# Where the sign levels of a block quantizer are summed, and in which order ScalarE makes them

### What is the reference?

```python
_GRID = [0.0, 0.5, 1.0, 1.5, 2.0, 3.0, 4.0, 6.0]
_MID = [0.25, 0.75, 1.25, 1.75, 2.5, 3.5, 5.0]

def fp4_quant_dequant(x):
    xb = x.reshape(shape[:-1] + (shape[-1] // 16, 16))
    scale = jnp.maximum(jnp.max(jnp.abs(xb), axis=-1, keepdims=True) / 6.0, 1e-12)
    xn = xb / scale
    idx = jnp.searchsorted(_MID, jnp.abs(xn))
    return (_GRID[idx] * jnp.sign(xn) * scale).reshape(shape)

gate = fp4_linear(xn, w_gate)          # I = 2816, H = 1024
y = fp4_linear(xn, w_up)
h = jax.nn.silu(gate) * y
out = x + attention(xn) + fp4_linear(h, w_down)
```

### What was edited?

In the token and down stages GpSimd's three adds are gone, and `_q_post` adds s1, s2 and 2·s3 on VectorE in three operations, where it had one that added u. In the weight stage GpSimd keeps its adds. In all three stages the sign of v is made last, not second, and waits alone for the sign product of the piece before; the level signs wait only until s1, s2, s3 are free. VectorE's post part starts on s3 and waits for the sign only before the product. The buffers uA and uD go, and maskU is declared in another place.

```diff
-def _q_scal(scal, v_ap, a2_ap, sgn_ap, s1_ap, s2_ap, s3_ap, qbias, ss):
+def _q_scal(scal, v_ap, a2_ap, sgn_ap, s1_ap, s2_ap, s3_ap, qbias, ss,
+            s_wait=None, sgn_wait=None, s3_wait=None):
     ss.inc(scal.activation(a2_ap, v_ap, AF.Square))
-    ss.inc(scal.activation(sgn_ap, v_ap, AF.Sign))
     scal.wait_ge(ss.h, ss.v)
+    if s_wait is not None:
+        scal.wait_ge(s_wait[0], s_wait[1])
     ss.inc(scal.activation(s1_ap, a2_ap, AF.Sign, bias=qbias[:, 0:1]))
     ss.inc(scal.activation(s2_ap, a2_ap, AF.Sign, bias=qbias[:, 1:2]))
+    if s3_wait is not None:
+        scal.wait_ge(s3_wait[0], s3_wait[1])
     ss.inc(scal.activation(s3_ap, a2_ap, AF.Sign, bias=qbias[:, 2:3]))
+    if sgn_wait is not None:
+        scal.wait_ge(sgn_wait[0], sgn_wait[1])
+    ss.inc(scal.activation(sgn_ap, v_ap, AF.Sign))
...
@@ _q_post
-    vec.wait_ge(sv.h, sv.v)
-    sv.inc(vec.scalar_tensor_tensor(L[:, 0:n], u[:, 0:n], 0.0, L[:, 0:n], ALU.add, ALU.add))
+    if u is not None:
+        vec.wait_ge(sv.h, sv.v)
+        sv.inc(vec.scalar_tensor_tensor(L[:, 0:n], u[:, 0:n], 0.0, L[:, 0:n], ALU.add, ALU.add))
+    else:
+        s1, s2, s3 = s123
+        vec.wait_ge(sv.h, sv.v)
+        sv.inc(vec.scalar_tensor_tensor(L[:, 0:n], s1[:, 0:n], 0.0, L[:, 0:n], ALU.add, ALU.add))
+        vec.wait_ge(sv.h, sv.v)
+        sv.inc(vec.scalar_tensor_tensor(L[:, 0:n], s2[:, 0:n], 0.0, L[:, 0:n], ALU.add, ALU.add))
+        vec.wait_ge(sv.h, sv.v)
+        sv.inc(vec.scalar_tensor_tensor(L[:, 0:n], s3[:, 0:n], 2.0, L[:, 0:n], ALU.mult, ALU.add))
     vec.wait_ge(sv.h, sv.v)
+    if sgn_wait is not None:
+        vec.wait_ge(sgn_wait[0], sgn_wait[1])
     sv.inc(vec.tensor_mul(L[:, 0:n], L[:, 0:n], sgn[:, 0:n]))
...
@@ weight stage, ScalarE
                                 scal.wait_ge(sv.h, EVW[("v", c)])
                                 if c >= 2:
                                     scal.wait_ge(sv.h, EVW[("L3", c - 2)])
-                                if c >= 1:
-                                    scal.wait_ge(sv.h, EVW[("q1", c - 1)])
-                                    scal.wait_ge(sq.h, EVW[("pool", c - 1)])
                                 _q_scal(scal, vWb[c % 2][:, 0:cw], a2Wb[c % 2][:, 0:cw],
                                         sgnW[:, 0:cw], s1W[:, 0:cw], s2W[:, 0:cw],
-                                        s3W[:, 0:cw], qbias, ss)
-                                assert ss.v == EVW[("s3", c)]
+                                        s3W[:, 0:cw], qbias, ss,
+                                        s_wait=(sq.h, EVW[("pool", c - 1)] - 2) if c >= 1 else None,
+                                        s3_wait=(sq.h, EVW[("pool", c - 1)]) if c >= 1 else None,
+                                        sgn_wait=(sv.h, EVW[("q1", c - 1)]) if c >= 1 else None)
...
@@ down stage, ScalarE (the token stage is changed in the same way)
-                                    if pv is not None:
-                                        scal.wait_ge(sv.h, EVD[("q1",) + pv])
-                                        scal.wait_ge(sq.h, EVD[("pool",) + pv])
                                     _q_scal(scal, vDb[Pg % 2][:, 0:pw], a2Db[Pg % 2][:, 0:pw],
                                             sgnD[:, 0:pw], s1D[:, 0:pw], s2D[:, 0:pw],
-                                            s3D[:, 0:pw], qbias, ss)
+                                            s3D[:, 0:pw], qbias, ss,
+                                            s_wait=(sv.h, EVD[("srel",) + pv]) if pv is not None else None,
+                                            sgn_wait=(sv.h, EVD[("q1",) + pv]) if pv is not None else None)
...
@@ down stage, GpSimd
                         for gt in range(NTOT + 1):
-                            if gt <= NTOT - 1:
-                                for pq in range(3):
-                                    Pg = 3 * gt + pq
-                                    pw = pwidths[pq]
-                                    gpsimd.wait_ge(ss.h, EVD[("s3", gt, pq)])
-                                    pv = prevp(gt, pq)
-                                    if pv is not None:
-                                        gpsimd.wait_ge(sv.h, EVD[("comb",) + pv])
-                                    _q_pool(gpsimd, s1D, s2D, s3D, uD, pw, sq)
-                                    assert sq.v == EVD[("pool", gt, pq)]
                             if gt >= 1:
```

More of the change, by code:

```diff
@@ L30 @@
 QPRE_INCS = 5
-QPOST_INCS = 7
+QPOST_U = 7
+QPOST_S = 9
 QSC_INCS = 5
@@ L80, in _q_pool, with _q_post @@
     g.wait_ge(sq.h, sq.v)
-def _q_post(vec, nblk, bstats, boff, a2, sgn, u, L, out_bf, sv):
+def _q_post(vec, nblk, bstats, boff, a2, sgn, u, L, out_bf, sv, sgn_wait=None,
+            s123=None):
     n = 16 * nblk
@@ L150, in build_nc @@
         uneg = sb("uneg", [128, 16], F32)
-        maskU = sb("maskU", [128, 1024], BF16)
         sc0 = sb("sc0", [128, 1024], F32)
@@ L161, in build_nc @@
         qbias = sb("qbias", [128, 3], F32)
+        maskU = sb("maskU", [128, 1024], BF16)
         stats = sb("stats", [128, 16], F32)
@@ L331, in build_nc @@
             s3A = g1sb("s3A", [128, 1024], BF16)
-            uA = g1sb("uA", [128, 1024], BF16)
             Wqkv_sb = g1sb("Wqkv_sb", [128, NKC, I3], BF16)
@@ L386, in build_nc @@
                         if t >= 1:
-                            cv += QPOST_INCS
+                            cv += QPOST_S
                             EVA[("post", t - 1)] = cv
-                            EVA[("L3", t - 1)] = cv - 3
-                            EVA[("comb", t - 1)] = cv - 2
+                            EVA[("L3", t - 1)] = cv - 5
+                            EVA[("srel", t - 1)] = cv - 2
                             EVA[("q1", t - 1)] = cv - 1
@@ L399, in build_nc @@
                             cs += 1; EVA[("a2", t)] = cs
+                            cs += 3; EVA[("s3", t)] = cs
                             cs += 1; EVA[("sgn", t)] = cs
-                            cs += 3; EVA[("s3", t)] = cs
                         if t >= 1:
@@ L409, in build_nc @@
                             cp += 1; EVA[("txq", t)] = cp
-                        if t <= T - 1:
-                            cq += QPL_INCS; EVA[("pool", t)] = cq
                     ldav = lambda t: ldA + 16 * (t + 1)
@@ L452, in _ @@
                                     b = t - 1
-                                    vec.wait_ge(ss.h, EVA[("sgn", b)])
-                                    vec.wait_ge(sq.h, EVA[("pool", b)])
+                                    vec.wait_ge(ss.h, EVA[("s3", b)])
                                     if b >= 2:
@@ L457, in _ @@
                                     _q_post(vec, 64, bstats, 72 * (b % 2), a2Ab[b % 2],
-                                            sgnA, uA, sc5, xqA[b % 2][:], sv)
+                                            sgnA, None, sc5, xqA[b % 2][:], sv,
+                                            sgn_wait=(ss.h, EVA[("sgn", b)]),
+                                            s123=(s1A, s2A, s3A))
                                     assert sv.v == EVA[("post", b)]
@@ L483, in _ @@
                                         scal.wait_ge(sv.h, EVA[("L3", t - 2)])
-                                    if t >= 1:
-                                        scal.wait_ge(sv.h, EVA[("q1", t - 1)])
-                                        scal.wait_ge(sq.h, EVA[("pool", t - 1)])
                                     _q_scal(scal, vAb[t % 2][:], a2Ab[t % 2][:], sgnA[:],
-                                            s1A[:], s2A[:], s3A[:], qbias, ss)
-                                    assert ss.v == EVA[("s3", t)]
+                                            s1A[:], s2A[:], s3A[:], qbias, ss,
+                                            s_wait=(sv.h, EVA[("srel", t - 1)]) if t >= 1 else None,
+                                            sgn_wait=(sv.h, EVA[("q1", t - 1)]) if t >= 1 else None)
+                                    assert ss.v == EVA[("sgn", t)]
                                 if t >= 1:
@@ L533, in _ @@
                             for t in range(T + 1):
[L534 to L539, removed]
                                 if t >= 1:
@@ L869, in build_nc @@
                     if c >= 1:
-                        cv += QPOST_INCS
+                        cv += QPOST_U
                         EVW[("post", c - 1)] = cv
@@ L877, in build_nc @@
                         EVW[("a2", c)] = cs
+                        cs += 3
+                        EVW[("s3", c)] = cs
                         cs += 1
                         EVW[("sgn", c)] = cs
-                        cs += 3
-                        EVW[("s3", c)] = cs
                     if c >= 1:
@@ L919, in _ @@
                                 wsrc, wdst, r, c0, cw = chl[b]
-                                vec.wait_ge(ss.h, EVW[("sgn", b)])
+                                vec.wait_ge(ss.h, EVW[("s3", b)])
                                 vec.wait_ge(sq.h, EVW[("pool", b)])
@@ L925, in _ @@
```

(44 more changed lines are left out.)

### What does the profiler show before the change?

The page is one execution under the profiler, slowest core; times in us unless marked ns, Lnnn a source line. Parts: engine busy times, 40 slices in busy tenths (PEclk is TensorE's granted clock), DMA queues, the critical chain, the costliest instruction groups (busy, mean ns, idle before and its releaser), DMA issues. The chain is left out here.

```text
span 6493.6 us, 40102 instructions; the slowest of 8 cores (6464.1 to 6493.6 us)
## 1 busy us (share of the span) xinstructions
PE 2203.7 (34%) x12373; PEld 1077.9 (17%) x12373; DVE 2887.6 (44%) x3152; ACT 1557.7 (24%) x2218; POOL 1389.7 (21%) x837
## 2 busy tenths in 40 slices
PE   1444446444446200000002334333433443343344
PEld 0111233111134000000001112111111111121111
DVE  2344223444323455555555454444345444444543
ACT  1222221222221233333332221222222112222221
POOL 1122111122211233333332211121122112111211
PEclk9666657666656555555556667666666766676676
DMA  4111114111112200000000000000000000000000
GB/s 75 32 40 36 45 45 128 33 39 39 37 48 87 76 26 26 26 29 24 25 27 12 17 8 16 17 8 16 16 17 8 17 17 9 15 17 16 8 17 15
DMA packets 86058, 196.71 MB, mean 30 GB/s; under 512 B 42295, under 2 KB 42311, under 8 KB 85847
## 3 DMA queue, kind: packets, MB, share of 16 engines
q0 software_dynamic: 26544, 100.74, 5.1%
q1 hardware_dynamic: 59304, 93.42, 4.8%
HBM read 135.41 MB, written 67.12 MB: 31 GB/s over the span
## 5 line engine op out<-in xcount | busy, mean ns | idle before, releaser
L92 DVE SCALAR_TENSOR_TENSOR sc<-sc 128x1024 f32<-128x1024 f32 (+1 forms) x588 | 688.4, 1171 | 62.4 <-DVE sc L92 0.9
L75 POOL TENSOR_TENSOR uD<-s1D,s2D 128x1024 bf16<-128x1024 bf16 (+1 forms) x96 | 187.8, 1956 | 1958.8 <-ACT s3D L71 1958.8
L949 PE MATMUL psT<-ident,wq_bf 128*128 128x128 bf16 x528 | 67.1, 306 | 1279.8 <-DVE wq_bf L98 1118.7
L66 ACT ACTIVATE sc<-sc 128x1024 f32<-128x1024 f32 x132 | 134.4, 1018 | 1528.6 <-DVE sc L96 1513.0
L1199 DVE TENSOR_TENSOR sc<-pairbuf,psU 128x512 f32<-128x512 f32 x96 | 66.0, 688 | 891.8 <-ACT pairbuf L1152 891.8
L1119 PE MATMUL psT<-ident,hq 128*128 128x128 bf16 x704 | 77.9, 274 | 1086.2 <-ACT hqT L1170 1077.4
L89 DVE TENSOR_SCALAR sc<-sc 128x1024 f32<-128x1024 f32 (+1 forms) x196 | 130.6, 667 | 582.6 <-POOL sc L79 510.5
L1131 PE MATMUL psA<-wdqT,hqT 128*128 128x512 bf16 x1408 | 369.6, 430 | 37.4 <-ACT hqT L1170 37.4
L75 POOL TENSOR_TENSOR sc<-s1W,s2W 128x1024 f32<-128x1024 bf16 (+1 forms) x68 | 141.9, 2087 | 890.3 <-ACT wuqT L974 292.6
L440 DVE TENSOR_SCALAR sc<-sc,stats 128x1024 f32<-128x1024 f32 x32 | 56.9, 1777 | 601.5 <-ACT stats L466 601.5
L1218 DVE TENSOR_TENSOR sc<-psA,sc 128x512 f32<-128x512 f32 x32 | 22.1, 691 | 640.9 <-PE psA L1131 640.9
(11 more groups left out here) (191 smaller groups left out, 6559.2 us busy)
## 6 DMA issues: line engine op xcount, KB each, us to landing
sc<-xin SPq DMA_DIRECT2D x64, 512.0 KB
qkv_dram<-qkv_tile POOLq DMA_DIRECT2D x32, 768.0 KB, 3.8
partial_dram<-sc POOLq DMA_DIRECT2D x32, 512.0 KB, 3.6
sc<-partial_dram SPq DMA_DIRECT2D x32, 512.0 KB
out<-sc POOLq DMA_DIRECT2D x32, 512.0 KB, 2.9
wrow<-wg SPq DMA_DIRECT2D x22, 512.0 KB
wrow<-wu SPq DMA_DIRECT2D x22, 512.0 KB
xqT_dram<-xqTst POOLq DMA_DIRECT2D x32, 256.0 KB, 4.4
```

Of the source, the lines that this page charges most:

```text
L66: ss.inc(scal.activation(a2_ap, v_ap, AF.Square))
L75: sq.inc(g.tensor_tensor(u[:, 0:n], s1[:, 0:n], s2[:, 0:n], ALU.add))
L92: sv.inc(vec.scalar_tensor_tensor(L[:, 0:n], a2[:, 0:n], c, L[:, 0:n], ALU.is_gt, ALU.add))
L949: m = tensor.transpose(psT[:, 128 * k:128 * (k + 1)], wqW[c % 2][:, 128 * k:128 * (k + 1)], ident[:])
```

### How fast was the old version?

| | |
|---|---|
| time, median of 3 | 6505.86 us (6475.51 to 6549.5) |
| the profiled execution | 6495.43 us, span 6493.6 us |
| busy: VectorE | 2887.6 us (44%) |
| busy: TensorE | 2203.7 us (34%) |
| busy: ScalarE | 1557.7 us (24%) |
| busy: GpSimd | 1389.7 us (21%) |
| mean granted TensorE clock | 0.640 |
| L92, VectorE, three comparisons a piece | 588 operations, mean 1171 ns |
| down stage: ScalarE's Square (L66) waiting for VectorE's sign product (L96) | 1283.6 us in 95 waits |

### What did the forecast say?

The bound differs by stage: engines taking turns in the weight stage, then VectorE's own work; chain waits and collisions in the down stage. 6506 - 430 (weight) - 160 (down) - 20 (token) = 5896 us, predicted as 5900, range 5810 to 6030.

### Did it help?

Faster: a run takes 5.9% less time than it did.

The changed kernel takes 6164.21 us (median of 10 runs, 6114.48 to 6238.98), beside 6498.34 us of the kernel before in 10 runs. Five of the changed kernel's ten runs fell into a slower state, in which the cores of one or both dies show a lower clock (6197 to 6239 us), so the ratio, 0.9405 with a 95% interval of 0.9357 to 0.9453, compares the other five (6114 to 6132 us) with those of before. The change is faster, but the medians differ by 334 us where 606 were forecast (6506 to 5900), and the time lies above the range by either count.

What follows compares the result with a forecast made beforehand.

Steps and rivals of the forecast that it cites:

- looser waits in the weight stage: Weight stage: Square and the next piece's level signs no longer wait for the sign product; 6.5 x 66, some 430 us saved.
- about 1 us of collision with GpSimd: Weight stage: VectorE's loss per piece to GpSimd's adds, about 1 us within the forecast piece of 13.4 us.
- 12.3 us of VectorE's own work: Weight stage, per piece: VectorE works 3.6 us before and 8.7 us after the signs.
- 3.3 us of collision in the token stage: Token stage: L440 and the cast lose about 3.3 us to collision with GpSimd, which moving the adds gives back.
- what two small operations had waited: Down stage: two 64-column VectorE operations, slowed by GpSimd adds, give back 2.7 to 3.3 us in two of three pieces.
- the two added combining operations: Down stage: two more VectorE operations at 1.23 us each, 1.33 with the gap, cost 2.7 us a piece.
- Square left the chain: Down stage: Square no longer lies on the chain, a gain of 1.0 us.
- the signs began one operation earlier: Down stage: the signs start one VectorE operation earlier, a gain of 1.3 us.
- 5 us a tile and 160 us: Down stage, 32 tiles of three pieces: net about -2.3, -2.9 and +0.3 us a piece, 5 us a tile, 160 us saved.
- 20 us were forecast: Token stage, 32 tiles: about 3.3 us of collision gained against 2.7 for two added operations, 20 us saved.

### Why was the prediction right in direction and wrong in size?

The change took the kernel from 6498.34 to 6164.21 us (medians of all runs), and to 0.9405 of before in the runs that are compared; the prediction was 5900 us in a range of 5810 to 6030. It called "faster" rightly, and by the mechanism that it named, looser waits in the weight stage.

**The main cause of the gain is ScalarE's new order, with its looser waits, and not the freeing of GpSimd.** With the order changed and every add left on GpSimd the kernel took 5967.79 us (0.9169 of before). With the adds moved to VectorE and the order left alone it took 6514.41 us (1.0009). Both together give 0.9405: once the order is changed, moving the adds costs some 2.4% of the time before.

**The step that failed: "about 1 us of collision with GpSimd" in the weight stage.** There VectorE, ScalarE and GpSimd had worked on a piece one after another, and the new order lets them overlap. The prediction took a piece (up to 1024 columns of a weight matrix) to fall from 19.9 to 13.4 us: 12.3 us of VectorE's own work and 1 us for meeting GpSimd's adds, 430 us saved. The overlap came as forecast, with VectorE idle for no more than 0.53 us at a time in the whole stage, and its own work was sized about right: with no adds beside it and two operations more (2.66 us) a piece took 15.16 us, so 12.5. The collision measured 5.25 us a piece: three operations of 1.23 us took 3.09, 2.89 and 2.96. So a piece takes 17.77 us, and the stage saved 166 us, 264 less than forecast. That is more than all of the 240 us by which the profiled saving (370 us) fell short of the 610 forecast; the rest is the down stage, 11 us better, and 12 us in the first stage that the profiled core's late start before explains.

That the collision with GpSimd's adds is the cause was shown twice. With GpSimd's adds of the weight stage taken over by VectorE, the two products returned to 1.23 us, the piece took 15.16 us with two operations more, and the stage 990 us in place of 1141. With only the third add left out, exactly one of the three operations returned to 1.23 us and the piece took 16.03 us.

**Why it was sized wrong.** The prediction gives no working for the 1 us. In the trace before, the operations that were seen to lose time beside a GpSimd add had one input: `tensor_scalar` operations on the scales, 1.35 and 1.70 us instead of 0.20 and 0.13, and in the token stage a `tensor_scalar` and a cast of 1024 columns. Two-input operations of the post part never met an add there, because they waited for its result; only the product that makes v (L62) did, in seven pieces, where it had started first and kept its 1.23 us while the add, of 768 columns, took 1.87 us (once 2.23) in place of 1.63. So the overlap that the change creates is one that the old schedule hardly had, and its price could not be read as small from rows without it. But the form of the wait was readable at full size, in the very rows behind the prediction's 3.3 us of collision in the token stage:

```profile
361.52 1.77 DVE L440 TENSOR_SCALAR sc<-sc,stats 128x1024 f32<-128x1024 f32 x1 [22.45 <-ACT stats L466]
362.89 2.38 POOL L77 TENSOR_TENSOR uA<-uA,s3A 128x1024 bf16<-128x1024 bf16 x1
363.40 2.42 DVE L445 CAST attn_tm<-sc 128x1024 bf16<-128x1024 f32 x1
365.42 2.38 POOL L79 TENSOR_TENSOR uA<-uA,s3A 128x1024 bf16<-128x1024 bf16 x1
```

The cast takes 2.42 us where it takes 0.69 with GpSimd idle, and ends 0.55 us after L77; L77 ends 1.98 us after L440, and L79 1.98 us after the cast. That is the same taking of turns: each meeting costs most of an add, 1.7 us here, and three adds that meet three VectorE operations cost three times that. By a sum of 12.3 + 3 x 1.7 = 17.4 us the forecast would have been within 0.4 us of the piece, had it also been assumed that two-input operations wait like the cast, of which only the seven meetings of L62 gave a sign.

The Trainium skill states this rule, in "SBUF — State Buffer", section "Who interferes with whom": VectorE and GpSimd share one pair of SBUF ports as an exclusive lock, and a VectorE instruction with two SBUF inputs contends with a GpSimd instruction that reads SBUF, while a reduction on trn2 doesn't. The traces agree: the two-input operations (3.09, 2.89 and 2.96 us) waited for the add to end, and in the down stage of the kernel with the adds on GpSimd a reduction beside an add kept its 1.22 us. The prediction did not use it.

**What held.** In the down stage the adds were off the chain, and their removal gave back only what two small operations had waited, about 6 us a tile; the two added combining operations took 1.33 us each with their gap; Square left the chain and the signs began one operation earlier. Forecast were 5 us a tile and 160 us, measured 5.1 and 171. The same sum made for the moved adds with the old order, before that kernel ran, gave a loss of 45 us there, and 46 were measured. In the token stage 20 us were forecast. One tile's run from the normalization to the scale product went from 17.14 to 16.77 us, 12 us over 32 tiles, and the medians of the eight cores differ by 11; the 32 us of the profiled cores hold a late start of one of them, so that here about half of the forecast came.

**What the prediction did not ask.** It summed the change as one thing. Summed by itself before its run, though after the changed kernel's trace had been read, the new order with every add on GpSimd was expected to be the faster, and it was: with the adds on GpSimd the level signs need only free s buffers and finish under VectorE's post part, so one ScalarE operation is left between the sign product and the next Silu, where the moved adds leave four. That kernel's tile took 84.7 us against 89.05. It pays for it with a sign product and a scale product of 3.17 and 2.96 us in place of 1.23, and still wins. Part of the second is hidden: in one piece of its down stage Silu's output, which the next operation of VectorE needs, is there only at 4639.99, while a scale product of 1.23 us would have ended at 4639.69.

### What carries over to other kernels?

When a change makes two engines overlap for the first time, price the overlap itself: on VectorE and GpSimd, count the meetings of two-input VectorE operations with GpSimd adds, and charge each with most of a whole add (1.7 us here at 1024 columns), not with a share of bandwidth. Casts and `tensor_scalar` operations in the trace before, if they are lengthened there, show that price. Split a change into its halves and sum each alone; a half that frees an engine that was off the path buys little, and here, by putting its work on an engine that was on the path, it took back part of what the other half gave. The order of operations on an engine is worth a look before its amount of work: put first what needs only free buffers, and last what waits for the far end of the chain.

### What did the runs show of the hardware?

- A VectorE operation on 1024 columns with two inputs in SBUF and a GpSimd add hardly progress together: in the weight stage the VectorE operations (1.23 us alone) ended 1.07 to 1.09 us after the add before them, and in the full pieces read each later add (2.12 us alone) ended 1.98 us after the VectorE operation before it. Queued against each other they alternate, one by one.
- The time spent blocked is counted as busy: 1.23 us became 2.89 to 3.17 on VectorE, and 2.12 became 2.92 on GpSimd. VectorE's busy time in the weight stage rose from 733 to 1057 us with the same 799 instructions.
- One input in SBUF does not save a VectorE operation from it. Before, in the token stage, a `tensor_scalar` of 1024 columns beside the adds took 1.77 us (0.81 without them) and a cast 2.42 us (0.69); `tensor_scalar` operations on 64 scales took 1.35 and 1.70 us (0.20 and 0.13).
- Operations with one input in PSUM, and reductions, were untouched by it: with the order changed and the adds on GpSimd, the product of Silu and up (0.67 us) and the reduction (1.22 us) ran beside an add in the down stage (2.66 us from 4623.37) and kept their time. So did, in the kernel before (core 1), all 95 reductions of the token and down stages that overlapped an add (1.22 us, or 0.95 at 768 columns), and the 65 reciprocals of the scales (0.55 us, or 0.45).
